# Products on the identity in TensorE's spare stretches of a two-layer recurrence

**Profile.** The page is one execution under the profiler, slowest core; times in us unless marked ns, Lnnn a source line. Parts: engine busy times, 40 slices in busy tenths (PEclk is TensorE's granted clock), DMA queues, the critical chain, the costliest instruction groups (busy, mean ns, idle before and its releaser), DMA issues.

```text
span 244.9 us, 12629 instructions
## 1 busy us (share of the span) xinstructions
PE 227.5 (93%) x4631; PEld 193.3 (79%) x4631; DVE 219.7 (90%) x1557; ACT 117.8 (48%) x906; POOL 4.0 (2%) x12
## 2 busy tenths in 40 slices
PE   6999898999989899998989989898999989899993
PEld 4888787878878787887878778787878878787882
DVE  6669999999988989999997989999999999979884
ACT  3445455554544445454553544545554554545441
POOL 1400000000000000000000000000000000000000
PEclk9999999999989979999997979999999999979655
DMA  6000001000010000100010000100001000000000
GB/s 184 12 4 25 24 23 37 25 25 19 19 43 11 21 21 21 32 21 21 11 43 21 11 21 21 32 21 21 21 22 31 21 21 21 12 15 13 15 13 11
DMA packets 11969, 6.20 MB, mean 25 GB/s; under 512 B 1446, under 2 KB 11692, under 8 KB 11948
## 3 DMA queue, kind: packets, MB, share of 16 engines
q1 hardware_dynamic: 11792, 5.66, 8.1%
q10 hardware_dynamic: 156, 0.27, 0.3%
HBM read 3.82 MB, written 2.10 MB: 24 GB/s over the span
## 4 chain that ended last, share of the span: by engine, by line
DVE 61%; PE 21%; ACT 9%; issue 5%; DMA 1%; SPq 0%; ACTq 0%
DVE cell_bank L539 11%; ACT act_bank L453 8%; DVE hT L546 8%; DVE u_low L577 7%; DVE pair L560 6%; DVE u_rest L572 5%; DVE acts L566 5%; PE gate_f L253 4%; DVE x1T L585 4%; DVE h_high L547 4%; PE gate_f L230 4%; DVE outT L593 4%; DVE h_low L553 4%; PE a L279 3%; DVE scan_add L533 3%
## 5 line engine op out<-in xcount | busy, mean ns | idle before, releaser
L253 PEld LDWEIGHTS gate_f<-hT,wh_raw 128*128 128x128 f32 x254 | 42.1, 207 | 38.4 <-DVE hT L546 34.5
L436 ACT ACTIVATE act_bank<-gate_f 128x32 f32<-128x32 f32 x127 | 23.1, 182 | 79.6 <-PE gate_f L253 79.6
L253 PE MATMUL gate_f<-hT,wh_raw 128*128 128x32 f32 x254 | 51.1, 285 | 10.7 <-DVE hT L546 10.7
L271 PE MATMUL a<-h_high,w1x_part 128*128 128x32 f16 x768 | 42.1, 178 | 0.9 <-DVE h_low L553 0.9
L453 ACT ACTIVATE act_bank<-cell_bank 128x32 f32<-128x32 f32 x128 | 23.3, 182 | 36.7 <-DVE cell_bank L539 36.6
L539 DVE TENSOR_TENSOR_SCAN cell_bank<-scan_mul,scan_add 128x64 f32<-128x64 f32 x128 | 38.6, 301 | 1.1 <-ACT scan_add L436 1.1
L279 PE MATMUL a<-acts,w1h_part 128*128 128x32 bf16 x762 | 38.6, 178 | 0.0
L273 PE MATMUL a<-h_low,w1x_fp 128*128 128x32 f16 x256 | 35.7, 178 | 0.0
L539 DVE TENSOR_TENSOR_SCAN cell_kept<-scan_mul,scan_add 128x64 f32<-128x64 f32 x128 | 34.2, 267 | 0.0
L546 DVE TENSOR_TENSOR hT<-out_gate,act_bank 128x32 f32<-128x32 f32 x128 | 23.8, 186 | 10.5 <-ACT act_bank L453 1.2
L271 PEld LDWEIGHTS a<-h_high,w1x_part 128*128 128x128 bf16 x768 | 31.9, 97 | 1.3 <-ACT acts L459 0.9
(11 more groups left out here) (97 smaller groups left out, 612.8 us busy)
## 6 DMA issues: line engine op xcount, KB each, us to landing
xT<-in_x_dram SPq DMA_DIRECT2D x46, 64.0 KB, 1.8
out_dram<-outT SPq DMA_DIRECT2D x32, 64.0 KB, 1.6
wx_s<-in_L_cond_Wx_dram SPq DMA_DIRECT2D x1, 256.0 KB, 2.7
wh_raw<-in_L_cond_Wh_dram ACTq DMA_DIRECT2D x1, 256.0 KB, 2.9
w_raw<-in_L_cond_weight_dram SPq DMA_DIRECT2D x1, 256.0 KB, 3.5
bias_rows<-in_biases_dram ACTq DMA_DIRECT2D x1, 3.0 KB
condT<-in_cond_dram SPq DMA_DIRECT2D x1, 16.0 KB, 2.5
```

What stands on the lines that cost most here:

```text
L253: nc.tensor.matmul(gate_step(GATE_F, j), wh_raw[:, GATE_F * P:(GATE_F + 1) * P], hT[:, (j - 1) % RING, :], start=False, stop=True, skip_gr ...
L271: nc.tensor.matmul(to, w1x_part[:, w, q * P:(q + 1) * P], h_high[:, j % PARTS, :], start=False, stop=False, skip_group_check=True)
L436: return nc.scalar.activation(out, gate_step(q, j), func)
```

**Old kernel.**

- time, median of 3 runs: 246.23 us (245.77 to 249.11)
- profiled execution: 246.65 us, its span 244.9 us
- busy share of the span: TensorE 93%, weight load 79%, VectorE 90%, ScalarE 48%, GpSimd 2%
- mean granted TensorE clock: 0.931 of full speed
- chain that ended last, by engine: VectorE 61%, TensorE 21%, ScalarE 9%

**Reference program.**

```python
def step0(carry, xw_t):                 # xw = x @ Wx + b, LSTM
    prev_h, prev_c = carry
    a = xw_t + prev_h @ Wh
    i = sigmoid(a[:, :H]); f = sigmoid(a[:, H:2*H]); o = sigmoid(a[:, 2*H:3*H])
    g = tanh(a[:, 3*H:])
    next_c = f * prev_c + i * g
    next_h = o * tanh(next_c)
    return ((next_h, next_c), next_h)

def step1(h, xt):                       # UGRNN
    m = concatenate([xt, h], axis=-1) @ weight + bias
    c = tanh(m[:, units:]); g = sigmoid(m[:, :units] + 1.0)
    h_new = g * h + (1.0 - g) * c
    return (h_new, h_new)

x = x + layer0(x)                       # x: (32, 128, 128) = rows, steps, features
x = x + layer1(x)
```

**Modification.** Three places issue more products of the identity (read as bfloat16) with itself, whose results nobody reads. Four more are issued ahead of the first projection (15 in place of 11, 256 columns each). At k = 0 and k = 1 of every group of eight steps, except the very first step, 4 and 6 products of 128 columns each go to the part of the i gate's bank that has been used, after a wait until the functions of i and g and the kept part of the cell of this step are done. At k = 6 and k = 7 of the last group, 6 such products each go to the used part of the forget gate's bank, after a wait for the function of the forget gate.

```diff
--- before.py
+++ after.py
@@ -35,7 +35,7 @@
 
 LIFT = 64.0
 FP16_MAX = 65504.0
-WARM = 11
+WARM = 15
 
 
 def two_layer_recurrence(nc, xt, h_first, wx, wh, b, w1, out_t):
@@ -307,6 +307,12 @@
             for _ in range(WARM):
                 nc.tensor.matmul(a1[1][:, 0:2 * P], idle[:, 0:P], idle[:, :], start=True, stop=True,
                                  skip_group_check=True)
+
+            def warm_used(q, times):
+
+                for _ in range(times):
+                    nc.tensor.matmul(gate_banks[q][:, 0:P], idle[:, 0:P], idle[:, 0:P], start=False, stop=False,
+                                     skip_group_check=True)
 
             pe.wait_ge(x_in[0], 16)
             pe.wait_ge(wx_in, 16)
@@ -368,6 +374,12 @@
 
                     ends = last and m == 1
                     steps = BODY - 1 - j if ends else GS
+                    if k < 2 and not (first and j == 0):
+                        pe.wait_ge(scan_in_ready, 2 * s + 1)
+                        warm_used(GATE_I, 6 if k else 4)
+                    if ends and k > 5:
+                        pe.wait_ge(f_ready, s)
+                        warm_used(GATE_F, 6)
                     if k == BEGIN[GATE_F] - 1:
                         for chunk in (range(3) if m == 0 else range(4, 5)):
                             if not ends:
```

**Predicted.** At full clock the circle from VectorE's scan over ScalarE and h to TensorE's forget sum was taken to bound the step. 246.2 - 5.5 - 1.4 - 0.4 = 238.9, set at 239.2 us as one fall may survive; range 237.2 to 243.0 us.

**Effect.** Run time went down by 3.9%.

The changed kernel takes 237.71 us (median of 4 runs, 237.57 to 237.81). On the same chip one more run of the kernel before took 248.37 us, which makes its median 247.3 us; the ratio is 0.9609, with a 95% interval of 0.9532 to 0.9687. Ratios here compare only the runs within 1.5% of a kernel's fastest, while medians count all runs, so the two can differ. The profiled execution's span is 236.0 us instead of 244.9 us. The kernel before also spreads widely: in a larger set, 19 runs lay between 244.04 us, at a mean granted clock of 0.958, and 253.5 us, at 0.899; the changed kernel stays at 0.994 to 0.996.

The account below looks back on a forecast made before the run.

Parts of the forecast that it names:

- the start: Ahead of the first projection: four more products delay it some 0.4 us, full speed maybe before 10 us, 0.4 us gained on balance.
- the five stretches: Half-clock stretches after steps k = 0 and 1, before 227.57 us: cost 5.5 us together, all expected to vanish.
- the sixth: Half-clock stretch from 227.57 us to the end: costs 1.9 us in all, of which 1.4 us was expected to go.
- The fillers: Added products at k = 0 and 1: six take 0.32 us at 2.4 GHz, fit the 0.45 us before h, delay nothing.
- a late fall: Possible clock fall where the last projections shrink; allowed for by booking 1.4 of 1.9 us for the end.
- a surviving fall: One clock fall that may remain despite the products; the forecast was set at 239.2 us instead of 238.9 us.
- The strongest way named to the other side: Clock falls all the same, fillers delay h's sum in slow stretches, start loses 0.4 us: 247.5 us; within 2%, chance 0.23.

**Why the forecast time held, and where its sum was off.**

**The main cause: TensorE's clock no longer falls in the steps.** In the kernel before, five stretches in the middle and one from 228 us on ran at a granted clock of 0.50 (1.2 GHz), each behind the two steps of a group of eight in which TensorE has no projection to do and waits 0.23 and 0.45 us for h. With the products in those two steps alone the kernel took 240.37 us against 247.19 us, ratio 0.9784 (0.9713 to 0.9856), and the clock was 1.00 from 12 to 228 us. With the waits that stand ahead of these products and no product, it took 246.51 us, ratio 0.9997 (0.9946 to 1.0048), and the clock fell as often as before. So it is the products' activity that acts. Of the 8.9 us by which the profiled pair differs, 6.4 us come this way and 2.5 us from the start. The page TensorE: Matmul & The Clock Gate of the Trainium skill says in its section What's actually happening that the clock is held back by default and that activity frees it; the pair of runs agrees, 240.37 against 246.51 us. The same page, in its section Why this matters for your kernels, warns for this of idle gaps several times as long as the 0.45 us found here; by that rule no fall was due, and the measurement decides: repeated short gaps were enough.

**The price of the falls was sized to within 0.5 us.** The forecast read it from the scans: 5.5 us for the five stretches, each as its time less 1.73 us a step, and 1.4 of 1.9 us for the sixth, 6.9 us in all. Between the scans of step 3 and of the last step the profiled pair differs by 6.4 us, and with the products of the two steps alone by 6.5 us (222.75 against 233.39 - 17.11 = 216.28 us). Of the 6.4 us, 1.5 us lie in the last six steps (11.96 us before, 230.62 - 220.20 = 10.42 us after), and 4.9 us are left for the five stretches, 0.6 us less than booked. Half of that is a slip: two of the five hold a step at which one body of 16 steps passes into the next, and in the changed kernel, at full clock, six such steps take 1.9 us instead of 1.73 as well. The reading worked because at full clock the step is set by the circle of VectorE's scan, ScalarE, the new state h and TensorE's forget sum, and the rest of TensorE's work only follows, so a fall costs what the step loses, not what the products take longer.

**The fillers, the products that nobody reads, were rightly taken to cost nothing at full clock.** The forecast fitted them into TensorE's waits for h. Six products take 0.51 us in the timeline of the changed kernel, from the start of the first to the end of the last, and end 0.07 us before the forget sum; the sums stay 1.73 us apart. Even fewer do: with only the six products in the second of the two steps the kernel took 239.83 us, against 246.71 us for the kernel before on that chip, with the clock at 1.00 and the 0.23 us of waiting left in place behind the first. At half clock they do cost: without the four extra products at the start, the six of step 1 took 0.83 us and the scan of step 3 came 0.3 us later than in the kernel before (17.11 against 16.78 us). With them the start is at full clock and this cost is gone.

**The step that missed is the start.** The forecast charged 0.4 us of delay to the first projection, expected full speed some time before 10 us, and booked a gain of 0.4 us. Measured, VectorE's scan of step 3 moved from 16.78 to 14.29 us, 2.5 us; with and without the four extra products, the steps' products being there in both, it stood at 14.66 and 17.11 us. Both terms were off. The delay of the first projection was 0.1 us (4.69 against 4.59 us), and 0.3 us with the four extra products alone (4.88 us), since the inputs land at about 4.6 us and the row of 11 products ends at 4.05 us, so most of the added row lies in the gap. And full speed was there with the first projection: its two passes took 0.44 us instead of 0.80 us, and all of TensorE's work in the first steps, which lay on the path in the kernel before, went at that pace. From the first projection to the forget sum of step 1 TensorE took 10.08 - 4.59 = 5.5 us before and 8.08 - 4.69 = 3.4 us after, and before, the chain that ended last ran through TensorE alone from the first projection to 16.2 us; half speed lasted there at least to the projection of 256 columns at 14.57 us, which took 1.19 us where the one at 16.96 us took 0.68 us. After, the chain leaves TensorE at 7.1 us for ScalarE and VectorE. The forecast gave the return as one guessed number, for TensorE having no gap, and did not price what an early full clock does to the work behind it. Nor is the closed gap the cause: with the start's and the steps' products but none at the end, TensorE waited 0.64 us for the inputs behind its 15 products, and the first projection still took only 0.49 us. All three profiled executions with 15 products show it at 0.44 to 0.49 us, all five with 11 at 0.79 or 0.80 us. What the 15 products did and 11 did not was to run on until 4.8 us, past the 4.05 us at which the 11 end.

**The parts are not independent.** The four extra products alone took 245.1 us against 247.19 us, ratio 0.9974 (0.9934 to 1.0015), not to be told from nothing, where the start is worth about 2 us with the steps' products behind it. In its profiled execution, the longest of eleven, the clock fell again at about 11.4 us, behind the first unfilled step, and of the 1.8 us won at the scan of step 3 only 0.9 us were left at that of step 6. That the same eats the gain in the other ten is not shown.

**The last steps.** The forecast allowed for a late fall where the last projections shrink. With all parts none came in the profiled execution before 233 us, behind TensorE's last product. Without the last products the last step took 1.97 us in place of 1.73; together with the tail behind it these products are worth about 0.25 us. Alone they gained nothing: two executions took 246.6 and 246.7 us and two 253.1 and 253.6 us, and the kernel before ranges from 244.04 to 253.5 us.

The forecast of 239.2 us was 1.5 us above the 237.71 us measured: about 2 us too little for the start and 0.3 us allowed for a surviving fall that did not come, against 0.5 us too much for the steps and the end (6.9 booked, 6.4 in the profiled pair), and 0.4 us that the profiled execution of the kernel before (246.65 us) took longer than the 246.2 us from which the sum starts. So the total came close in part because these misses offset each other. The strongest way named to the other side, a clock that falls in spite of the products, did not happen: none of the four profiled executions with the steps' products shows a fall between 12 and 228 us, and the mean granted clock of all 16 lay at 0.980 or above, where the kernel before reached 0.958 at best.

**Left open.** Between 40 and 220 us the kernel before has the two waits of 0.23 and 0.45 us in each of 13 groups, yet the clock fell behind only five of them. What singles these out, why the kernel before has more falls in some executions than in others, and why the clock came back inside the last group of eight steps in one execution and not in another, is not settled by these runs.

**What to carry to other kernels.**

Where a step is set by another engine, look at the granted clock by small windows and not by the mean: price each stretch at half clock by what the pacing engine's step loses in it, then fill the longest recurring wait of TensorE with products that end before its next input, and try whether that one alone is enough. Count the start too: with a row of products that is too short, all of the setting up can run at half speed, and it shows in the duration of the first projection. Here a row of 2.53 us was too short and one of 3.30 us was enough, even with a wait of 0.64 us behind it. Test a start-up filler together with the ones of the steps, as its gain is kept only if the clock holds behind it.

**What the runs showed of the hardware.**

- The granted clock fell in the steps of the kernel before, where TensorE never waited longer than 0.45 us, behind stretches in which it was busy 1.55 of 2 us.
- Behind 15 products and a wait of 0.64 us for the inputs the first projection took 0.49 us, behind 11 products and a wait of 0.54 us it took 0.80 us.
- The granted clock's row says 1.00 for the first microseconds in both kernels, while the same projection of 128 columns takes 0.80 us in one and 0.44 us in the other. At the start the durations tell the clock, not the row. Windows from 4.7 to 8 us of before and after:

```profile
4.70:8.00 3.30, 3.30 (x15) 2.95 (x15) 2.01 (x5) 0.50 (x3) 0.53 (x1) 1.00 0.47 147
```

```profile
4.70:8.00 3.30, 3.05 (x22) 2.40 (x21) 2.26 (x8) 1.50 (x9) 0.73 (x2) 1.00 0.44 134
```
